# The last 14 expert tiles of an MoE feed-forward replaced by 11 tiles of two 64-row bands

## What was changed

The number of tiles falls from 39 to 36. The first 25 are as before. The last 11 are mixed: rows 0 to 63 belong to one expert and rows 64 to 127 to another (or the same). In both layers the rows of a band are stationary, 64 columns wide, and write their own 64 partitions of the output, and the weights move. Both bands' W1 come from HBM, into four buffers of 1 MB. The first layer's output now has rows on partitions, so VectorE adds b1 from a tile of bias rows, TensorE turns the result with eight transposes, and ScalarE applies the relu. The second band's W2 is first copied by ScalarE from the resident W2 to a fixed place. The bias rows (b1 and b2 joined, 1280 values) are spread to 64 partitions for each band by DMA from HBM. VectorE picks two experts for each mixed tile, 64 rows at a time.

```diff
 FC = F // P
-TILES = TOK // P + E - 1
+FULL = TOK // P - E + 1
+BAND = 64
+BANDS = P // BAND
+MIXED = -(-((TOK - FULL * P) // BAND + E - 1) // BANDS)
+TILES = FULL + MIXED
+PICKS = FULL + BANDS * MIXED
 REGION = TOK + P
...
 
         warm = sb("warm", [P, 1], F32)
         w1_now = [sb(f"w1_now{i}", [P, KC, F], F32) for i in range(3)]
+        w1_more = sb("w1_more", [P, KC, F], F32)
+        w1_bands = [[w1_now[1], w1_more], [w1_now[2], w1_now[0]]]
+        w2_now = sb("w2_now", [P, 2, F], F32)
+        t_bias = [sb(f"t_bias{i}", [P, F + D], F32) for i in range(2)]
+        hid_rows = [p_t[:, H // 2 * i:H // 2 * i + H // 2, :].rearrange("p h t -> p (h t)") for i in range(2)]
         b1_now = [sb(f"b1_now{i}", [P, FC], F32) for i in range(2)]
...
                     if i >= 4:
                         sp.wait_ge(y_read, 2 * (i - 3))
-                    if i >= FULL_TILES:
+                    if i < FULL:
+                        first = sp.value_load(tile_row[0:1, i:i + 1], min_val=0, max_val=SPARE)
+                        sp.dma_start(t_in[i % 4][:, :], routed[bass.ds(first, P), :]).then_inc(t_loaded[i % 4], 16)
+                    else:
                         sp.wait_ge(pads_out, 16 * E)
                         sp.wait_ge(spare_written, 16)
-                    first = sp.value_load(tile_row[0:1, i:i + 1], min_val=0, max_val=SPARE)
-                    sp.dma_start(t_in[i % 4][:, :], routed[bass.ds(first, P), :]).then_inc(t_loaded[i % 4], 16)
+                        for j in range(BANDS):
+                            n = band_pick(i, j)
+                            first = sp.value_load(tile_row[0:1, n:n + 1], min_val=0, max_val=SPARE)
+                            sp.dma_start(t_in[i % 4][band(j), :], routed[bass.ds(first, BAND), :]).then_inc(t_loaded[i % 4], 16)
...
-                if s.has_tile(-2):
+                if s.has_full(-2):
                     i = s.tile(-2)
                     if i >= 3:
                         sp.wait_ge(hid_done, 2 * (i - 2))
                     e = sp.value_load(tile_expert[0:1, i:i + 1], min_val=0, max_val=E - 1)
                     sp.dma_start(w1_now[i % 3][:, :, :].rearrange("p k f -> p (k f)"),
                                  w1_rows[bass.ds(e, 1)].rearrange("a p f -> (a p) f")).then_inc(w1_in[i % 3], 16)
+                if s.has_mixed(-2):
+                    i = s.tile(-2)
+                    m = mixed_at(i)
+                    for j in range(BANDS):
+                        n = band_pick(i, j)
+                        if m == 0:
+                            sp.wait_ge(hid_done, 2 * (i - 2))
+                        elif m == 1:
+                            sp.wait_ge(hid_done, 2 * (i - 2 + j))
+                        else:
+                            sp.wait_ge(rows_done, 2 * (m - 1))
+                        e = sp.value_load(tile_expert[0:1, n:n + 1], min_val=0, max_val=E - 1)
+                        sp.dma_start(w1_bands[m % 2][j][:, :, :].rearrange("p k f -> p (k f)"),
+                                     w1_rows[bass.ds(e, 1)].rearrange("a p f -> (a p) f")).then_inc(w1_bands_in[m % 2], 16)
...
 
+            def relu_mixed(i, half):
+
+                act.wait_ge(rows_turned, 2 * mixed_at(i) + half + 1)
+                act.activation(hid[i % 2][:, 4 * half:4 * half + 4, :], bank_s[:, 4 + 4 * half:8 + 4 * half, :],
+                               ACT.Relu).then_inc(mixed_read, 1)
+
+            def load_bias(i):
+
+                act.wait_ge(picked, 2 * picks_before(i + 1))
+                if mixed_at(i) >= 2:
+                    act.wait_ge(rows_read, 2 * (mixed_at(i) - 1))
+                    act.wait_ge(t_kept, i - 1)
+                for j in range(BANDS):
+                    n = band_pick(i, j)
+                    e = act.value_load(tile_expert[0:1, n:n + 1], min_val=0, max_val=E - 1)
+                    act.dma_start(t_bias[mixed_at(i) % 2][band(j), :], spread(b_rows[bass.ds(e, 1), :], 0, BAND)).then_inc(bias_in[mixed_at(i) % 2], 16)
...
+                if s.has_mixed(0):
+                    i = s.tile(0)
+                    act.wait_ge(y_done, i - 1)
+                    relu_mixed(i, 0)
+                    relu_mixed(i, 1)
+                    n = band_pick(i, 1)
+                    e = act.value_load(tile_expert[0:1, n:n + 1], min_val=0, max_val=E - 1)
+                    if mixed_at(i) >= 1:
+                        act.wait_ge(y_done, i)
+                    act.activation(w2_now[:, :, :], w2_sb[:, bass.ds(2 * e, 2), :], ACT.Copy).then_inc(w2_set, 1)
                 if s.item(5) == NB:
                     pad_experts(act, range(1, E, 2))
+                if s.has_mixed(-2):
+                    load_bias(s.tile(-2))
             for n in range(FIRST, LAST + 1):
...
                 return last
+
+            def first_layer_mixed(i, half, bank):
+
+                for k in range(KC):
+                    for j in range(BANDS):
+                        w1 = w1_bands[mixed_at(i) % 2][j][:, k, 512 * half:512 * half + 512]
+                        last = pe.matmul(bank[band(j), :], t_nt[i % 2][:, k, band(j)], w1, start=(k == 0), stop=(k == KC - 1))
+                last.then_inc(rows_done, 1)
+
+            def second_layer_mixed(i, e):
+
+                pe.wait_ge(w2_set, mixed_at(i) + 1)
+                for c in range(FC):
+                    if c % 4 == 0:
+                        pe.wait_ge(mixed_read, 2 * mixed_at(i) + c // 4 + 1)
+                    cols = slice(D * (c % 4), D * (c % 4) + D)
+                    for j in range(BANDS):
+                        if j == 0:
+                            w2 = w2_sb[:, bass.ds(2 * e + c // 4, 1), cols].rearrange("p a d -> p (a d)")
+                        else:
+                            w2 = w2_now[:, c // 4, cols]
+                        last = pe.matmul(bank_y[band(j), 0:D], hid[i % 2][:, c, band(j)], w2, start=(c == 0), stop=(c == FC - 1))
+                last.then_inc(y_done, 1)
+
+            def mixed_step(s):
+
+                before_it = s.tile(1)
+                n = picks_before(before_it)
+                e = pe.value_load(tile_expert[0:1, n:n + 1], min_val=0, max_val=E - 1)
+                if s.has_tile(0):
+                    i = s.tile(0)
+                    m = mixed_at(i)
+                    pe.wait_ge(w1_bands_in[m % 2], 16 * BANDS * (m // 2 + 1))
+                    pe.wait_ge(t_turned_read, i + 1)
+                    if m == 0:
+                        pe.wait_ge(hid_read, FC * i)
+                    else:
+                        pe.wait_ge(rows_read, 2 * m)
+                    first_layer_mixed(i, 0, bank_o)
+                    first_layer_mixed(i, 1, bank_s[:, 0:4, :].rearrange("p c t -> p (c t)"))
+                pe.wait_ge(y_read, 2 * before_it)
+                if before_it < FULL:
+                    second_layer(before_it, 0, e)
+                    second_layer(before_it, 1, e).then_inc(y_done, 1)
+                else:
+                    second_layer_mixed(before_it, e)
+                if s.has_tile(-1):
+                    turn_rows(s)
+                if s.has_tile(0):
+                    if m >= 1:
+                        pe.wait_ge(mixed_read, 2 * m)
+                    for half in range(2):
+                        pe.wait_ge(rows_read, 2 * m + half + 1)
+                        flat = bank_s[:, 4 + 4 * half:8 + 4 * half, :].rearrange("p c t -> p (c t)")
+                        turn(flat, 0, [hid_rows[m % 2][:, P * c:P * c + P] for c in range(4 * half, 4 * half + 4)]).then_inc(rows_turned, 1)
+
+            def turn_rows(s):
+
+                i = s.tile(-1)
+                pe.wait_ge(t_ln, i + 1)
+                if s.turn_in_y_bank():
...
 
+            def mixed_bias(t):
+
+                m = mixed_at(t)
+                bias = t_bias[m % 2]
+                dve.wait_ge(t_loaded[t % 4], loaded(t))
+                dve.wait_ge(bias_in[m % 2], 16 * BANDS * (m // 2 + 1))
+                dve.wait_ge(y_read, 2 * (t - 1))
+                dve.tensor_tensor(t_res[t % 2][:, :], t_in[t % 4][:, 0:D], bias[:, F:F + D], ALU.add).then_inc(t_kept, 1)
+                for half in range(2):
+                    src = bank_o if half == 0 else bank_s[:, 0:4, :].rearrange("p c t -> p (c t)")
+                    cols = slice(512 * half, 512 * half + 512)
+                    dve.wait_ge(rows_done, 2 * m + half + 1)
+                    if m >= 2:
+                        dve.wait_ge(rows_turned, 2 * m - 2)
+                    dve.tensor_tensor(hid_rows[m % 2][:, cols], src[:, :], bias[:, cols], ALU.add).then_inc(rows_read, 1)
```

More of the change, by code:

```diff
@@ L58 @@
 PICK_AHEAD = 3
-FULL_TILES = TILES - 2 * E + 2
 AFTER_A = NB + 1
@@ L82, in tile, with has_full, has_mixed @@
         return self.number - LEAD - lag
+    def has_full(self, lag, least=0):
+        return least <= self.number - LEAD - lag < FULL
+    def has_mixed(self, lag):
+        return FULL <= self.number - LEAD - lag < TILES
     def turn_in_y_bank(self):
```

(77 more changed lines are left out.)

## The program it belongs to

```python
def _L0_xattn_ref(x, cond_k, cond_v, w_proj, b_proj):
    ...
    w = jax.nn.softmax(scores.astype(jnp.float32), axis=-1).astype(scores.dtype)
    out = jnp.einsum('bhts,bshd->bthd', w, v).reshape(B, T, W)
    return out @ w_proj.T + b_proj

def _L0_ffn_ref(x, Wr, br, W1, b1, W2, b2):
    D_MODEL, D_FF, N_EXP = (256, 1024, 8)
    B, S, D = x.shape
    xf = x.reshape(-1, D)
    logits = xf @ Wr.T + br
    expert_idx = jnp.argmax(logits, axis=-1)
    h = jax.nn.relu(jnp.einsum('td,efd->etf', xf, W1) + b1[:, None, :])
    y = jnp.einsum('etf,edf->etd', h, W2) + b2[:, None, :]
    out = y[expert_idx, jnp.arange(xf.shape[0])]
    return out.reshape(B, S, D)
x = x + _L0_xattn_ref(_layernorm(x, axis=-1), ctx_1024, ctx_1024, L0_xattn_w_proj, L0_xattn_b_proj)
x = x + _L0_ffn_ref(_layernorm(x, axis=-1), L0_ffn_Wr, L0_ffn_br, L0_ffn_W1, L0_ffn_b1, L0_ffn_W2, L0_ffn_b2)
```

## Baseline

| | before |
|---|---|
| median of 3 runs | 537.37 us (537.31 to 537.39) |
| the profiled execution, its own time | 537.12 us |
| its span in the trace | 535.2 us |
| mean granted TensorE clock | 0.98 of full speed |
| PE / PEld busy | 504.7 / 446.7 us (94% / 83% of the span) |
| DVE / ACT / POOL busy | 289.6 / 251.0 / 153.8 us |
| DMA | 88.54 MB, 165 GB/s over the span |
| PE busy from 400 to 510 us | 110.0 of 110 us |

### Profiler output for the unedited kernel

How to read it: one execution, slowest core, us unless ns; L and a number is a source line. 1 busy time by engine, 2 the same in 40 slices (tenths; PEclk the granted TensorE clock), 3 DMA queues, 4 the chain that set the end, 5 groups by cost and what they waited for, 6 DMA issues and landing times.

```text
span 535.2 us, 16389 instructions
## 1 busy us (share of the span) xinstructions
PE 504.7 (94%) x5815; PEld 446.7 (83%) x5815; DVE 289.6 (54%) x1385; ACT 251.0 (47%) x577; POOL 153.8 (29%) x277
## 2 busy tenths in 40 slices
PE   6779999996999999999999999999999999999992
PEld 6567877775888888888888888889999999999992
DVE  6567888887755555555555555344443433443110
ACT  4356677664655444444555444443333333333330
POOL 3124545525323333333332222332211101111101
PEclk9599999999999999999999999999999999999998
DMA  8365666858644544444444433455566665545400
GB/s 225 116 188 182 195 190 181 269 166 304 218 127 148 161 137 167 151 150 150 142 148 151 151 132 130 134 157 181 176 209 218 200 197 196 173 147 183 167 0 0
DMA packets 38158, 88.54 MB, mean 165 GB/s; under 512 B 5693, under 2 KB 24768, under 8 KB 32960
## 3 DMA queue, kind: packets, MB, share of 16 engines
q1 hardware_dynamic: 34096, 78.29, 45.4%
q0 software_dynamic: 3408, 8.66, 4.4%
q10 hardware_dynamic: 576, 0.56, 0.3%
HBM read 77.58 MB, written 10.82 MB: 165 GB/s over the span
## 4 chain that ended last, share of the span: by engine, by line
PE 73%; issue 0%; ACT 0%; DVE 0%; POOL 0%; POOLq 0%; DVEq 0%; ACTq 0%
PE second L507 26%; PE hidden L497 18%; PE scores L497 8%; PE scores L489 6%; PE mixed L578 3%; PE weighed L535 3%; PE weighed L481 3%; PE mixed L481 2%; PE mixed L552 2%; PE second L481 1%; PE mixed L545 0%; PE weighed L520 0%; ACT hid L417 0%; POOL out L375 0%; DVE q_t L836 0%
## 5 line engine op out<-in xcount | busy, mean ns | idle before, releaser
L507 PE MATMUL second<-w_sb,hid 128*128 x624 | 149.3, 382 | 1.0 <-issue 1.0
L507 PEld LDWEIGHTS second<-w_sb,hid 128*128 128x128 f32 x624 | 112.5, 190 | 13.2 <-issue 1.1
L417 ACT ACTIVATE hid<-hidden,b_now 128x128 f32<-128x128 f32 x220 | 62.9, 369 | 106.0 <-PE hidden L497 102.6
L497 PE MATMUL hidden<-t_nt,w_now 128*128 128x128 f32 x880 | 107.2, 275 | 0.0
L497 PEld LDWEIGHTS hidden<-t_nt,w_now 128*128 128x128 f32 x880 | 104.3, 192 | 1.1
L375 POOL DMA_INDIRECT out<-t_out,t_id x39 | 39.7, 1017 | 188.0 <-DVE t_id L844 188.0
L436 ACT ACTIVATE p_t<-scores 128x2048 f32<-128x2048 f32 x32 | 60.1, 1878 | 43.1 <-PE scores L489 43.1
L848 DVE TENSOR_REDUCE smax<-scores 128x16 f32<-128x2048 f32 x32 | 73.2, 2287 | 7.4 <-PE scores L489 6.7
L389 POOL TENSOR_TENSOR xr_sb<-xr_sb,b_proj_sb 128x256 f32<-128x256 f32 x32 | 23.3, 727 | 95.1 <-DMA xr_sb<-in_x 95.1
L417 ACT ACTIVATE hid<-scores,b_now 128x128 f32<-128x128 f32 x92 | 26.3, 368 | 48.9 <-PE scores L497 47.6
L489 PE MATMUL scores<-q_t,k_t 32*128 32x128 f32 x1024 | 38.5, 287 | 7.6 <-DVE smax L848 7.6
(11 more groups left out here) (110 smaller groups left out, 675.5 us busy)
## 6 DMA issues: line engine op xcount, KB each, us to landing
w_now<-in_w_rows SPq DMA_DIRECT2D x39, 1024.0 KB, 5.4
k_t<-in_ctx_heads SPq DMA_DIRECT2D x32, 256.0 KB, 3.5
w_sb<-in_w_chunks SPq DMA_DIRECT2D x16, 512.0 KB, 4.6
t_in<-routed SPq DMA_DIRECT2D x39, 136.0 KB, 2.2
v_one<-in_ctx_rows SPq DMA_DIRECT2D x32, 136.0 KB, 3.5
x_sb<-in_x SPq DMA_DIRECT2D x32, 128.0 KB, 2.9
xr_sb<-in_x SPq DMA_DIRECT2D x32, 128.0 KB, 3.4
b_sb<-in_b SPq DMA_DIRECT2D x1, 1024.0 KB, 7.9
```

Of the source, the lines that this page charges most:

```text
L417: act.activation(hid[i % 2][:, n, :], src[:, c, :], ACT.Relu, bias=b1_now[i % 2][:, n:n + 1]).then_inc(hid_read, 1)
L497: last = pe.matmul(bank[:, c, :], w1_now[i % 3][:, k, f:f + P], t_nt[i % 2][:, k, :], start=(k == 0), stop=(k == KC - 1))
L507: last = pe.matmul(bank_y[:, 0:D], hid[i % 2][:, n, :], w2, start=(n == 0), stop=(n == FC - 1))
```

## Timing with the edit

The edit cost 2.3% of the run time.

The changed kernel takes 548.48 us (median of 4, 546.39 to 551.85) against 537.38 us on the same chip (median of 4, 537.31 to 538.1): a ratio of 1.0231, 95% interval 1.0186 to 1.0276. It is slower by some 11 us; 531.0 us was forecast, within 526.5 to 541.0. The profiled execution took 551.85 us, with a span of 550.0 us.

What follows compares the result with a forecast made beforehand. The prediction took TensorE to bind, with DMA close behind: 537.4 us less 101.4 for 14 whole tiles plus 93.6 for eleven mixed ones gives 529.6; with 1.4 for DMA waiting, 531.0 us, range 526.5 to 541.0.

Steps and rivals of the forecast that it cites:

- the term for DMA: Mixed tile's transfers: 3.02 MB at 333 GB/s gives 9.1 us; 1.4 us added to the total for some waiting.
- that hope: Mixed tile's loads: the large W1 packets should do better than the mixture measured at 333 GB/s while busy.
- the TensorE term: Mixed tile: layers 3.56 and 3.46 us, turns 0.21 and 0.85 us, copy and switching 0.1 us: 8.2 us, 90.2 for eleven.
- The two bands do run side by side: Both layers of a mixed tile: two bands cost once, inferred from weighed-value matmuls, 32 in 1.09 us against 3.56 unpacked.
- The copy of the second W2: ScalarE's copy in each mixed tile: 1.88 us, ending just before the second layer wants it; 0.1 us added with group switching.
- The engines alone: Whole kernel by TensorE alone: 537.4 - 101.4 + 93.6 = 529.6 us.
- 3.4 had been forecast: Last tile: no first layer hides the relus, the expert's register load and the W2 copy, 3.4 us more.
- The way to the slower side: DMA no better, bias rows spread slowly: mixed tile 9.4 us, kernel 542.8 us; slower overall given 0.23.

## Afterwards

### Why the prediction was wrong

**The main cause: the mixed tile is bound by DMA, not by TensorE.** A mixed tile took 10.3 us in the changed kernel (ten in 103.03 us), against the 8.25 us that the engines need: with the loads of W1 and bias rows left out from the third mixed tile on, nine tiles took 8.25 us each and the kernel 532.67 us, 0.7% faster than before. In the changed kernel the DMA engines were full (share 1.03 from 440 to 510 us) at 294 GB/s, and the 3.02 MB of a mixed tile at that rate are 10.3 us. (The ten periods include the last one, 8.05 us with nothing left to load; the nine before it average 10.55 us.) Leaving out the 0.66 MB of bias rows alone, or one of the two W1 alone (1.05 MB), each brought the tile back to 8.25 us, with TensorE busy all the time. Eleven tiles at 8.25 us would have been worth it against fourteen at 7.24 us; eleven at 10.3 us (113 us) are more than the 101.4 us they replace.

**The step that failed** is the term for DMA. The prediction had 9.1 us for a mixed tile, from the 333 GB/s that the load queue of the kernel before moved while busy, then set it aside for TensorE's 8.2 us, because the large packets of W1 should do better than the mixture, and added only 1.4 us to the whole. For W1 alone that hope was right: in the run without bias rows the engines moved 283 GB/s at a share of 0.76, 372 GB/s while busy. But with the bias rows they moved 304 GB/s while busy (234 at a share of 0.77, with one W1) and 294 GB/s when full. The change added a transfer that the rate was not measured on. A queue's rate while partly busy was taken for what it can sustain, with a margin of 10% between the two candidates for the limit (8.2 and 9.1 us) that should have been read the other way: 9.1 is larger than 8.2, and the larger of the two sets the time. With 9.1 us the prediction's own sum gives 537.4 - 101.4 + 11 x 9.1 + 3.4 = 539.5 us, no gain; the rest of the miss comes mainly from the rate itself, 294 instead of 333 GB/s, which is 1.2 us more for each tile that waits for its loads.

The runs with loads left out from the third mixed tile on price each transfer in engine time per tile, as DMA share times 8.25 us. With neither W1 nor bias rows it is 0.9 us (share 0.11), for token rows and output. With both W1 and no bias rows it is 6.3 us, so 2.7 us per W1. With one W1 and the bias rows it is 6.4 us, so 2.8 us for these, as much as for a W1 of 1.6 times their bytes. The sum of all is 9.1 us, already more than 8.25. The tile in fact took 10.3 us.

The queues of the same traces show where most of the last 1.2 us lies: in the packets of W1, which take longer beside the bias rows. The queue of W1 and token rows kept the engines for 5.9 us a tile without bias rows (72.1% of 8.25 us), and for 7.3 us in the changed kernel (70.8% of 10.3 us), for the same bytes. It moved 372 GB/s of its busy time without bias rows, 318 with them and one W1, 310 in the changed kernel. Why they slow each other stays open. It was the same with each expert's bias row stored 64 times in HBM (549.3 us, 10.1 us a tile) and with the bias rows in the same queue as W1 (552.18 us, 10.2 us a tile), so neither the repeated row nor the second queue is the cause.

The Trainium skill ("DMA: Bandwidth & Descriptors", Specifications) gives about 358 GB/s as the limit of HBM for one core. By that figure 3.02 MB would be an estimated 8.4 us, close to TensorE's need. The measurement differs and decides: this mixture stayed below the figure, at 294 GB/s with all engines full, and single slices of that stretch lie above it, at up to 431 GB/s.

**The clock fell too, but nothing shows it as a second cause.** The prediction had no term for it. Between 430 and 530 us TensorE was not busy for 14.0 us, and in three stretches of 10 us its granted clock was 0.83, which takes 1.7 us of its work in each, 5.1 us in all: after a wait of 2.4 us a pass over 512 columns took 0.85 us, the lower level of 1.2 GHz, instead of 0.43 us. Not every such wait was followed by a fall: after one of 2.66 us, up to 431.99, the stretch from 430 to 440 us kept a clock of 1.00. Together these are 19.1 us of TensorE's time, against 19.5 us by which the ten periods exceed those of the run without loads (103.03 against 83.55 us). They tell how TensorE spent the longer tile and not what made it longer: the DMA engines were just as full in the stretches of low clock (share 1.02 to 1.03), and with all loads in one queue the clock fell in one of the ten stretches instead of three, while a tile took 10.2 us all the same. The Trainium skill says the same of the two levels ("TensorE: Matmul & The Clock Gate", Part 1: The HAM clock gate): the array's clock falls from 2.4 to 1.2 GHz when TensorE has been idle; the trace agrees, with 0.43 us a pass at one level and 0.85 us at the other.

**What was right: the TensorE term.** 8.2 us were forecast for a mixed tile and 8.25 us measured with DMA out of the way. The two bands do run side by side: their matmuls start within 0.04 us of each other and a pass over 512 columns takes 0.43 us for both, where the unpacked matmuls before took 1.78 us for 16 of 128 columns, 0.45 us for 512. The prediction had inferred this from matmuls packed four abreast, 17 columns each. The Trainium skill's "TensorEngine Tiling (Array Packing)", Theoretical Speedup, has up to 2x for a dimension of 64 or less, and here the trace agrees. The copy of the second W2 was hidden in every tile but the last, as forecast.

**Both ends cost a little more than forecast.** The engines alone were to save 7.8 us; the run without loads saved 3.7 us of span (531.5 against 535.2 us). The differences: 1.3 us in the first mixed tile, whose turned rows are awaited since nothing stands between their turn and the first layer; 0.9 us for its successor's W1; about 0.6 us from 8.25 instead of 8.2 over eleven tiles; and in the last tile 3.0 us of wait for the W2 copy, where 3.4 had been forecast, but followed by a second layer that ran in part at the lower clock and took 5.2 us, where its 16 passes take 3.4 at full clock: 1.7 us more. They sum to 4.1 us, which is what is to be explained. That it fits so well is in part luck: the two spans are from different chips, on which the medians of the kernel before differ by 1.1 us (537.38 and 536.29 us).

**The range** ended at 541.0 us. The way to the slower side that the prediction named, DMA at 9.4 us a tile, gave 542.8 us; it named the right mechanism with too low a price and too small a chance, and lay outside the stated range.

### What to carry to other kernels

When a change halves a tile and so doubles its weight loads, compare per tile the bytes at the rate that full DMA engines sustain with the time of the compute engine, and let the larger one set the sum, also where it is larger by only a tenth. Price each new kind of transfer by itself, and then beside the others: 0.66 MB of bias rows here cost as much engine time as 1.05 MB of W1, and the whole load took 10.3 us where its parts add up to 9.1. Once the DMA engines are full, idle time and a low clock of the compute engine are first of all signs of that limit.

### What the runs showed of the hardware

- Full DMA engines moved 294 to 300 GB/s of this mixture, whether the bias rows were one row read 64 times or 64 rows, and with one queue or with two; slices of a partly busy stretch had shown up to 434 GB/s.
- Bias rows (5 KB per partition) moved at 232 GB/s of their queue's busy time beside two W1 and at 272 GB/s beside one; the queue of W1 and token rows at 310 and 318 GB/s beside them and at 372 GB/s without them.
- Float32 matmuls of 64 stationary columns, contraction 128, run two abreast at no loss: 0.43 us for 2 x 512 moving columns, at 1.2 GHz 0.85 us, against 0.45 us for 512 columns unpacked.
- The changed kernel's time scatters (546.39 to 551.85 us) where before it kept to 537.31 to 538.1 us. The two shorter of its four executions had a mean granted clock of 0.983 and 0.980, the two longer 0.975 and 0.972. In which part they differ is not known.
